# Operand rings of four 512-column pieces, seventh raw slots, and an earlier set of loads in a two-level Strassen-Winograd matmul

### What does this kernel compute?

```
# x (2048, 2, 1024), W_enc (2, 1024, 4096), b_enc (4096), W_dec (2, 4096, 1024), b_dec (2, 1024), all float32
f     = relu(einsum('bld,ldf->bf', x, W_enc) + b_enc)
x_hat = einsum('bf,lfd->bld', f, W_dec) + b_dec
```

### Which lines change?

The rings hold four pieces of 512 columns instead of three of 1024, and `hi`, `lo` and the matmuls go piece by piece, in every product as in the first. The last piece of a product goes tile by tile, as the second half did. Both sides get a seventh raw slot. A11, B11, B12, A21 and B22 of the next outer step are loaded at position 0, and A12, B21 and A22 at position 3 (before: A11, B11, B12 at 0; A21, A12, B22 at 3; A22, B21 at 4). Sign changes, added terms and keeps are moved to match. VectorE's sums are taken apart: one goes after the second piece, the other after the fourth. `pieces(u, pos)` takes the place of `chunks(u, pos)` and counts four per product. The functions s3, s2, s1, s4, t3, t2, t4 and t1 each hold one of the sums, with the waits that they had.

```diff
-HALF = COLS // 2
 NT = 4
 PAIRS = NT // 2
 
-A_SLOTS, W_SLOTS, RING = 6, 6, 3
+A_SLOTS, W_SLOTS, RING = 7, 7, 4
...
-    now = {"11": 0, "12": 1, "21": 2, "22": 3, "G": 4, "spare": 5}
+    now = {"11": 0, "12": 1, "21": 2, "22": 3, "G": 4, "spare0": 5, "spare1": 6}
     for u in range(OUTERS):
         a.append(now)
-        now = {"11": now["spare"], "21": now["21"], "12": now["G"], "22": now["11"], "G": now["22"], "spare": now["12"]}
-    now = {"11": 0, "21": 1, "12": 2, "22": 3, "spare0": 4, "spare1": 5}
+        now = {"11": now["spare0"], "21": now["spare1"], "12": now["21"], "22": now["G"], "G": now["22"],
+               "spare0": now["11"], "spare1": now["12"]}
+    now = {"11": 0, "21": 1, "12": 2, "22": 3, "spare0": 4, "spare1": 5, "spare2": 6}
     for u in range(OUTERS):
         w.append(now)
-        now = {"11": now["spare0"], "12": now["spare1"], "22": now["12"], "21": now["11"], "spare0": now["22"], "spare1": now["21"]}
+        now = {"11": now["spare0"], "12": now["spare1"], "22": now["spare2"], "21": now["12"],
+               "spare0": now["11"], "spare1": now["21"], "spare2": now["22"]}
...
-NEG_AT = {(0, "11"): (-1, 2), (1, "11"): (-1, 3), (1, "12"): (-1, 4), (0, "21"): (-1, 7),
-          (0, "12"): (-1, 8), (1, "22"): (-1, 9), (0, "22"): (-1, 10), (1, "21"): (-1, 11)}
-
-NEG_ORDER = sorted(((u + NEG_AT[side, b][0]) * 2 * POSITIONS + NEG_AT[side, b][1] + (u == 1 and 2 < NEG_AT[side, b][1] < 5), list(NEG_AT).index((side, b)), u, side, b)
+NEG_AT = {(0, "11"): (-1, 2), (1, "11"): (-1, 3), (1, "12"): (-1, 4), (0, "21"): (-1, 5), (1, "22"): (-1, 6),
+          (0, "12"): (-1, 8), (1, "21"): (-1, 9), (0, "22"): (-1, 10)}
...
-        a_hi = sb("a_hi", [P, RING, HALF], f32r)
-        a_lo = sb("a_lo", [P, RING, HALF], f32r)
-        w_hi = sb("w_hi", [P, RING, HALF], f32r)
-        w_lo = sb("w_lo", [P, RING, HALF], f32r)
+        a_hi = sb("a_hi", [P, RING, N], f32r)
+        a_lo = sb("a_lo", [P, RING, N], f32r)
+        w_hi = sb("w_hi", [P, RING, N], f32r)
+        w_lo = sb("w_lo", [P, RING, N], f32r)
...
                 if pos == 0:
                     if u >= 1 and v < OUTERS:
-                        sp.wait_ge(a_split, chunks(u - 1, 6))
-                        sp.wait_ge(w_split, chunks(u - 1, 6))
+                        sp.wait_ge(a_split, pieces(u - 1, 6))
+                        sp.wait_ge(w_split, pieces(u - 1, 6))
                     load(v, 0, "11")
                     load(v, 1, "11")
                     load(v, 1, "12")
+                    load(v, 0, "21")
+                    load(v, 1, "22")
                 if pos == 3 and v < OUTERS:
                     sp.wait_ge(a_summed, SUMS_EACH * u + S4)
-                    sp.wait_ge(a_split, chunks(u, 2))
-                    load(v, 0, "21")
-                    sp.wait_ge(a_split, chunks(u, 3))
+                    sp.wait_ge(a_split, pieces(u, 2))
                     load(v, 0, "12")
-                    sp.wait_ge(w_split, chunks(u, 3))
-                    load(v, 1, "22")
-                if pos == 4 and v < OUTERS:
-                    sp.wait_ge(a_split, chunks(u, 4))
+                    sp.wait_ge(w_split, pieces(u, 3))
+                    load(v, 1, "21")
+                    sp.wait_ge(a_split, pieces(u, 3))
                     load(v, 0, "22")
-                    sp.wait_ge(w_split, chunks(u, 4))
-                    load(v, 1, "21")
...
                 if pos == 2:
                     add_term(v, 1, "12")
+                    add_term(v, 0, "21")
                 if pos == 3:
+                    add_term(v, 1, "22")
                     keep(v, 0, "11")
                     keep(v, 1, "11")
-                    add_term(v, 0, "21")
                 if pos == 4:
+                    keep(v, 1, "12")
+                    keep(v, 0, "21")
                     add_term(v, 0, "12")
-                    keep(v, 1, "12")
                 if pos == 5:
-                    add_term(v, 1, "22")
+                    add_term(v, 1, "21")
                     add_term(v, 0, "22")
-                    add_term(v, 1, "21")
-                    keep(v, 0, "21")
+                    keep(v, 1, "22")
                 if pos == 6:
                     keep(v, 0, "12")
-                    keep(v, 1, "22")
                 if pos == 0 and u > 0:
+                    keep(u, 1, "21")
                     keep(u, 0, "22")
-                    keep(u, 1, "21")
...
-            def make_hi(q, c):
+            def make_hi(q, k):
                 u, pos = divmod(q, POSITIONS)
-                t = 2 * q + c
+                t = KT * q + k
                 r = t % RING
-                cols = slice(c * HALF, (c + 1) * HALF)
+                cols = slice(k * N, (k + 1) * N)
                 if t >= RING:
                     act.wait_ge(tiles_done, tile_done(t - RING, NT - 1))
-                if c == 0:
+                if q == 0 and k < KT - 1:
+                    act.wait_ge(piece_loaded[0][k], 16)
+                elif q == 0 or k == 0:
                     wait_operand_a(u, pos)
                 act.activation(a_hi[:, r, :], slot(0, u, A_OF[pos])[:, cols], ACT.Copy).then_inc(a_hi_made, 1)
-                if c == 0:
+                if q == 0 and k < KT - 1:
+                    act.wait_ge(piece_loaded[1][k], 16)
+                elif q == 0 or k == 0:
                     wait_operand_w(u, pos)
                 act.activation(w_hi[:, r, :], slot(1, u, W_OF[pos])[:, cols], ACT.Copy).then_inc(w_hi_made, 1)
...
             for step in range(STEPS):
-                if step == 0:
-                    make_hi_first(0)
-                elif step < PRODUCTS:
-                    make_hi(step, 0)
-                negations(2 * step - 1)
-                if step == 0:
-                    make_hi_first(1)
-                elif step < PRODUCTS:
-                    make_hi(step, 1)
+                for k in range(KT):
+                    if k == KT // 2:
+                        negations(2 * step - 1)
+                    if step < PRODUCTS:
+                        make_hi(step, k)
...
-            def make_lo_a(q, c):
+            def make_lo(q, k):
                 u, pos = divmod(q, POSITIONS)
-                t = 2 * q + c
+                t = KT * q + k
                 r = t % RING
-                cols = slice(c * HALF, (c + 1) * HALF)
+                cols = slice(k * N, (k + 1) * N)
                 dve.wait_ge(a_hi_made, t + 1)
                 dve.tensor_tensor(a_lo[:, r, :], slot(0, u, A_OF[pos])[:, cols], a_hi[:, r, :].bitcast(f32), ALU.subtract).then_inc(a_split, 1)
-
-            def make_lo_w(q, c):
-                u, pos = divmod(q, POSITIONS)
-                t = 2 * q + c
-                r = t % RING
-                cols = slice(c * HALF, (c + 1) * HALF)
                 dve.wait_ge(w_hi_made, t + 1)
                 dve.tensor_tensor(w_lo[:, r, :], slot(1, u, W_OF[pos])[:, cols], w_hi[:, r, :].bitcast(f32), ALU.subtract).then_inc(w_split, 1)
-
-            def make_lo_first(c):
-                for h in range(KT // 2):
-                    k = c * (KT // 2) + h
-                    at, cols = slice(h * N, (h + 1) * N), slice(k * N, (k + 1) * N)
-                    for side, hi, lo, made, split in ((0, a_hi, a_lo, a_hi_made, a_split), (1, w_hi, w_lo, w_hi_made, w_split)):
-                        dve.wait_ge(made if h else piece_hi[side], c + 1)
-                        dve.tensor_tensor(lo[:, c, at], raw[side][:, 0, cols], hi[:, c, at].bitcast(f32), ALU.subtract).then_inc(split if h else piece_lo[side], 1)
 
...
+            def first_sum(u, pos):
+
+                if pos == 0:
                     s3(u)
                 if pos == 1:
                     s2(u)
                 if pos == 2:
...
+                    s1(u)
+                if pos == 3:
+                    t4(u)
+
+            def second_sum(u, pos):
+                if pos == 0 and u > 0:
+                    t3(u)
                 if pos == 1:
...
+                    t2(u)
+                if pos == 2:
+                    s4(u)
                 if pos == 3:
...
+                    t1(u)
...
             for step in range(PRODUCTS + 1):
                 if step < PRODUCTS:
                     u, pos = divmod(step, POSITIONS)
-                    if step == 0:
-                        make_lo_first(0)
-                        make_lo_first(1)
-                    else:
-                        make_lo_a(step, 0)
-                        make_lo_w(step, 0)
-                        make_lo_a(step, 1)
+                    for k in range(KT):
+                        make_lo(step, k)
+                        if k == 1 and step > 1:
+                            first_sum(u, pos)
                     if step == 1:
-                        make_lo_w(step, 1)
                         s3(u)
-                        sum_w(u, pos)
+                        t3(u)
+                        t2(u)
                         s2(u)
                     else:
```

(135 more changed lines are left out.)

41 lines of the change are left out of this document (4 added, 37 removed).

### What did one profiled run look like?

The page is one execution under the profiler, slowest core; times in us unless marked ns, Lnnn a source line. Parts: engine busy times, 40 slices in busy tenths (PEclk is TensorE's granted clock), DMA queues, the critical chain, the costliest instruction groups (busy, mean ns, idle before and its releaser), DMA issues.

```text
span 2164.7 us, 23245 instructions
## 1 busy us (share of the span) xinstructions
PE 2146.5 (99%) x9428; PEld 1773.8 (82%) x9428; DVE 1777.8 (82%) x1344; ACT 1112.2 (51%) x1113; POOL 174.3 (8%) x227
## 2 busy tenths in 40 slices
PE   9999999999999999999999999999999999999999
PEld 7878888888888888888887888888888888788887
DVE  7589789888877988898876788889888778888987
ACT  5545554555754355554584455556536544344442
POOL 0101101100000000000010010011001111101100
PEclk9999999999999999999999999999999999999999
DMA  9958997996955667764799799787958989989873
GB/s 303 328 209 249 325 289 202 296 344 203 303 193 212 216 193 235 189 200 163 250 294 303 276 269 322 240 222 199 258 203 242 287 247 291 303 234 232 220 190 78
DMA packets 74410, 531.07 MB, mean 245 GB/s; under 512 B 8512, under 2 KB 8512, under 8 KB 10048
## 3 DMA queue, kind: packets, MB, share of 16 engines
q0 software_dynamic: 32112, 233.85, 46.0%
q1 hardware_dynamic: 41040, 294.14, 34.7%
q10 hardware_dynamic: 1152, 1.60, 0.2%
HBM read 370.17 MB, written 159.38 MB: 245 GB/s over the span
## 4 chain that ended last, share of the span: by engine, by line
PE 87%; DMA 6%; DVE 4%; issue 2%; ACT 1%; SPq 0%; POOL 0%; DVEq 0%; POOLq 0%; ACTq 0%
PE ps L805 43%; PE ps L822 15%; PE ps L823 15%; PE ps L824 15%; DMA f_sum<-a_raw 1%; DMA x_sum<-a_raw 1%; DMA w_raw<-w_dec 1%; DVE w_lo L642 1%; DMA w_raw<-w_enc 1%; DVE a_lo L634 1%; DVE quarter L726 1%; DMA a_raw<-f_raw 1%; DMA a_raw<-xT 1%; DMA a_raw<-f_sum 0%; ACT a_raw L599 0%
## 5 line engine op out<-in xcount | busy, mean ns | idle before, releaser
L554 ACT ACTIVATE a_hi<-a_raw 128x1024 fp32r<-128x1024 f32 x390 | 412.8, 1058 | 759.7 <-PE ps L805 394.9
L634 DVE TENSOR_TENSOR a_lo<-a_raw,a_hi 128x1024 fp32r<-128x1024 f32 x390 | 475.1, 1218 | 298.0 <-ACT a_hi L554 297.9
L822 PE MATMUL ps<-a_hi,w_hi 128*128 128x512 f32 x1560 | 608.5, 390 | 6.5 <-DVE w_lo L642 6.3
L823 PE MATMUL ps<-a_lo,w_hi 128*128 128x512 f32 x1560 | 608.2, 390 | 0.0
L824 PE MATMUL ps<-a_hi,w_lo 128*128 128x512 f32 x1560 | 608.0, 390 | 0.0
L642 DVE TENSOR_TENSOR w_lo<-w_raw,w_hi 128x1024 fp32r<-128x1024 f32 x390 | 474.7, 1217 | 26.4 <-ACT w_hi L557 26.4
L557 ACT ACTIVATE w_hi<-w_raw 128x1024 fp32r<-128x1024 f32 x390 | 408.4, 1047 | 144.9 <-DVE w_raw L701 65.2
L726 DVE TENSOR_TENSOR quarter<-ps,quarter 128x1024 f32<-128x1024 f32 x326 | 386.8, 1216 | 39.2 <-PE ps L824 39.2
L805 PE MATMUL ps<-a_hi,w_hi 128*128 128x512 f32 x1560 | 387.4, 391 | 6.8 <-issue 6.8
L805 PE MATMUL ps<-a_lo,w_hi 128*128 128x512 f32 x1560 | 386.5, 390 | 0.0
L805 PE MATMUL ps<-a_hi,w_lo 128*128 128x512 f32 x1560 | 385.3, 389 | 0.0
(11 more groups left out here) (37 smaller groups left out, 713.7 us busy)
## 6 DMA issues: line engine op xcount, KB each, us to landing
w_raw<-w_dec SPq DMA_DIRECT2D x40, 1024.0 KB, 14.0
w_raw<-w_enc SPq DMA_DIRECT2D x39, 1024.0 KB, 13.7
w_raw<-w_enc POOLq DMA_DIRECT2D x32, 1024.0 KB, 12.1
w_sum<-w_raw POOLq DMA_DIRECT2D x32, 1024.0 KB, 16.6
w_raw<-w_sum SPq DMA_DIRECT2D x32, 1024.0 KB, 10.4
f_raw<-quarter SPq DMA_DIRECT2D x32, 1024.0 KB, 13.0
a_raw<-f_raw SPq DMA_DIRECT2D x32, 1024.0 KB, 9.9
a_raw<-f_raw POOLq DMA_DIRECT2D x32, 1024.0 KB, 13.7
```

The costliest lines, as they stand in the source:

```text
L554: act.activation(a_hi[:, r, :], slot(0, u, A_OF[pos])[:, cols], ACT.Copy).then_inc(a_hi_made, 1)
L634: dve.tensor_tensor(a_lo[:, r, :], slot(0, u, A_OF[pos])[:, cols], a_hi[:, r, :].bitcast(f32), ALU.subtract).then_inc(a_split, 1)
L822: pe.matmul(bank, w_hi[:, r, w], a_hi[:, r, x], start=False, stop=False, skip_group_check=True)
L823: pe.matmul(bank, w_hi[:, r, w], a_lo[:, r, x], start=False, stop=False, skip_group_check=True)
```

### What were the times without the change?

| what | value |
|---|---|
| time, median of 3 (lowest to highest) | 2165.98 us (2164.86 to 2166.58) |
| profiled execution: its own time, span | 2166.51 us, 2164.7 us |
| TensorE busy, matmuls | 2146.5 us (99%), 9428, of them 20 for warm-up |
| VectorE busy | 1777.8 us (82%) |
| ScalarE busy | 1112.2 us (51%) |
| DMA, mean over the span | 245 GB/s |
| granted TensorE clock, 0 to 60 us, and 120 to 2100 us | 0.94, 1.00 |
| TensorE matmuls in the stretch 120 to 700 us | 2559 in 579.90 us busy |
| VectorE busy in 1013 to 1024 us and in 1024 to 1035 us | 11.00 of 11 us in each |
| two 1024-column subtractions of VectorE in a row, starts | 1013.93 and 1015.06 us, the first 1.22 us long |

### What was expected?

TensorE was taken as the bound, busy 2146.5 of 2164.7 us, so only its waits and lower clock could be gained: 2166.0 - 7.5 (late block) - 2 (clock) - 0.8 (smaller pieces) = about 2156 us, range 2149 to 2168.

### What happened to the run time?

Change in run time: -0.25%.

The changed kernel takes 2160.49 us (median of 16 runs, 2158.59 to 2163.09) against 2165.93 us for the kernel before (median of 16, 2164.33 to 2168.24): a ratio of 0.9975, with a 95% interval of 0.9967 to 0.9982. It is 5.4 us faster. Its profiled execution took 2158.68 us with a span of 2156.5 us.

A forecast was written before the change was run, and what follows sets the result against it.

The forecast's parts named there:

- The late block is B21: Over a few outer steps, loading B21 a position sooner removes some 7.5 of 9.5 us of waits and about 2 us of lower clock.
- Pieces of half the size: In the first outer step's wait of about 3.6 us, half-size pieces bring the first operand some 0.8 us sooner.
- The price is on VectorE: At positions 0 to 3, eight pieces cost about 0.3 us more per product; 2.4 us lag against 2 to 4 margin.
- the finer rings' term in the sum: The 0.8 us subtracted for half-size pieces in the first outer step; VectorE's extra work was expected to hold, barely.
- The shorter lead: Lead falls to three quarters of a product; rival: used up at position 4, 0.5 us each, 2172 us; slower 0.17.
- The clock: TensorE's lower granted clock after its waits for the late block: about 2 us expected to go with those waits.

### Why was the prediction right about the time, and where its steps were not?

The forecast was 2156 us, range 2149 to 2168, faster; measured 2160.49, 5.4 us or 0.25% faster. The time lies in the range, with half of the gain that was forecast.

**The cause of the gain.** It is the new load plan (A21 and B22 loaded at position 0, A12, B21 and A22 at position 3, B21 ahead of A22), at 9.5 us: the kernel with the finer rings and the loads as before takes 2169.98 us, with the new plan 2160.49. The finer rings without it make the kernel 3.9 us slower (2166.05 to 2169.98), and the net is about the measured 5.4. Both were changed together for the room: per partition a seventh slot on either side takes 16 KB more, and the four rings shrink from 48 to 32 KB. Coarse rings with seven slots weren't tried; they need 16 KB more than either kernel uses.

**"The late block is B21; loaded sooner and added ahead of A22's term, it takes 7.5 of the 9.5 us of waits away, and 2 us of low clock."** This step saw half of the mechanism, and that its 9.5 us are also what the plan brought is luck. Of the 9.5 us that TensorE waited behind the first outer step in the kernel before, 3.2 stood in front of a product whose B21 was late; 3.4 stood behind S2 (one of VectorE's sums: it reads A22 and is written over A21), and 2.8 behind two sums in a row at position 2. From the kernel before to the kernel after these waits fell only from 9.5 to 5.6 us, and the three stretches with a late block gave 18 matmuls, 4.1 us; the 9.5 us are counted from the kernel with finer rings and the loads as before, whose waits were 11.4 us.

Near 100, 1170 and 1860 us, in three of the 28 outer steps, DMA is busy throughout (a share of 1.01 to 1.03 in 80 to 100, 1150 to 1170 and 1840 to 1860 us, in both kernels) and a block comes late. Near 100 us the last of the blocks lands at 100.5 to 102.3 us in every order of loads that was run (B21 at 101.37 before, A22 just ahead of 102.31 after; 103.7 where TensorE was held back in the first outer step). Two things are needed early there: B21, for ScalarE to split, and the start of S2, which needs A22 and also the store of A21, since S2 overwrites A21. With B21 merely put ahead of A22 in the kernel before, B21 came 7 us sooner (94.36 instead of 101.37), S2 still started at 106.78 behind the store of A21, and the time was 2167.69 against 2165.02. With the new positions and B21 last it was 2175.95. The gain needs both the earlier positions and B21's turn; then the store of A21 goes out at 65.18 instead of 80.00 us, B21 is there at 94.92 and S2 starts at 102.31 instead of 106.37. VectorE's waits for stores in front of S2 are 5.2 us in all in the kernel before, 25.7 with only B21's turn changed, and none in the kernel after. That A21's store is what the earlier positions put right is read from these waits; four loads move together, and that store was not moved alone.

The Trainium skill (DMA: Bandwidth & Descriptors, section "Issuing engines are not separate DMA queues") says that transfers started by ScalarE, SyncE or GpSimd end up on the same 16 DMA engines and interleave. The traces agree: loads of SyncE and stores of GpSimd share a busy share of 1.0, and exchanging two blocks exchanges their landings near 100 us and leaves the last one where it was.

**What it left out of the sum: the late block's second form.** The forecast left 2.0 us of these waits; 5.4 us (1.6, 1.5 and 2.4) and a drop of the granted clock to 0.76 behind the last of them stay, now because VectorE, in order, stands in front of S2 until A22 lands and doesn't split the pieces behind it. With S2 moved behind the fourth piece these waits vanish and the kernel takes 2152.22 us, 8.3 less.

**"Pieces of half the size bring the first operand 0.8 us sooner."** The step was sized right, its effect on the time was not. The wait in the first outer step ended 1.7 us sooner, 0.85 of it by the shorter copies (the copies themselves began 0.85 us earlier as well, at 30.55 us instead of 31.40), and with the clock, which stayed up in that execution, the fourth product began 4.55 us sooner. But with that lead taken away again by a longer wait of TensorE, the kernel took 2161.29 us, only 0.8 more, which is not clear of noise (2.7 more between the profiled executions): TensorE, later by the lead, then waited less at the late block.

**"The price is on VectorE, some 0.3 us per product, a lag of 2.4 us in four products against a margin of 2 to 4 us."** The size was right, 59.7 us more of VectorE's busy time in 196 products, 0.30 us each, and TensorE lost nothing by it: from 120 to 1060 us it did 4150 matmuls as against 4149. The step that failed is the finer rings' term in the sum. The forecast had them bring 0.8 us and cost nothing; alone they cost 3.9 us. This difference of 4.7 us is about the 4.5 us by which the forecast was too low. The shorter lead was paid for in the stretches with a late block: with the loads as before, the finer rings raised the waits behind the first outer step from 9.5 to 11.4 us and let the clock fall to a mean of 0.98 in 1060 to 1200 us, with 586 matmuls done instead of 598. The longer tail, 1.0 us, is a part of the 3.9.

**The clock.** The forecast took 2 us for it. In the kernel before, the first 16 matmuls behind the wait of 3.58 us in the first outer step took 6.6 us (33.50 to 40.10) instead of 3.6, with a granted clock of 0.70 to 0.74 in these windows, a mixture of 1.2 and 2.4 GHz. After a wait of 1.8 us it stayed at 1.00 in the profile of the changed kernel, and fell to 0.76 in another kernel that runs the same instructions up to there. The Trainium skill (TensorE: Matmul & The Clock Gate, section "Part 1: The HAM clock gate") puts the clock gate at one of two levels, and has, at a kernel's start, a number of slow matmuls that varies between runs of the same kernel. The trace agrees with the first: the first eight matmuls behind the wait start 0.445 us apart (33.50 to 37.06), against 0.227 at the full clock. For the second the two profiles with a wait of 1.8 us are the nearest that was seen; they are of two kernels.

### What carries over to other kernels?

When a block is late, list everything that its consumer waits for, the stores of what it overwrites included, and ask which of them lands last once the first is mended: here B21's turn alone, and the earlier loads (and with them A21's store) alone, each made the kernel slower, and together they brought 9.5 us. Near 100 us, with DMA saturated, the last block landed within 2 us of the same time in every order of loads; in such a place choose which block is last, and put the in-order engine's wait for it behind all work that doesn't need it (8.3 us here for moving one sum). A lead gained ahead of such a point is mostly given back there (4.6 us became 0.8 to 2.7), and the shorter ring cost at the late blocks, not at the engine that fills it.

### What did the runs show of the hardware that had not been expected?

In a saturated stretch transfers take long to land: in the kernel before, the three stores of 1 MB that GpSimd issued from 80 to 94 us took 26.2 us in the median, and two loads of 1 MB that SyncE issued near 83 us took 20.9. And equal waits of TensorE, 1.8 us each, were followed by a granted clock of 1.00 in one kernel's profile and 0.76 in another's, with the same instructions up to that point: about 1.7 us (the fourth product at 42.80 and 44.49 us) that no difference between the two programs accounts for.
